# Input in quarters, weights in order of use, and reordered load queues in a seven-layer hybrid model

**Trace summary.** One profiled execution on the slowest core, in us unless ns is written; L12 is line 12 of the kernel. 1 busy time (PEld: TensorE's weight loads), 2 busy tenths in 40 slices (PEclk: granted clock), 3 DMA queues, 4 the chain that ended last, 5 costly groups with the idle time before them and its releaser, 6 DMA issues. The chain is left out here.

```text
span 3034.7 us, 68702 instructions
## 1 busy us (share of the span) xinstructions
PE 2472.5 (81%) x25105; PEld 1658.0 (55%) x25192; DVE 2081.4 (69%) x4873; ACT 1836.1 (61%) x3580; POOL 897.9 (30%) x971
## 2 busy tenths in 40 slices
PE   7888868888888698777676677768999686899998
PEld 3433326643333384444344444447888465788988
DVE  5488886677777567799898899974333344666652
ACT  2588964315445443599788898973222333667778
POOL 2233324111111322455455555530000222223223
PEclk9979988969999798899999999988999767899999
DMA  4533302243432113601222022004000656622210
GB/s 158 150 70 69 69 3 100 83 105 57 57 45 26 72 59 109 115 11 20 30 29 28 3 29 29 2 6 167 1 1 1 146 100 99 132 37 32 33 43 8
DMA packets 283034, 177.09 MB, mean 58 GB/s; under 512 B 205649, under 2 KB 242529, under 8 KB 280673
## 3 DMA queue, kind: packets, MB, share of 16 engines
q1 hardware_dynamic: 273552, 164.55, 26.0%
q10 hardware_dynamic: 9168, 8.41, 1.2%
HBM read 113.84 MB, written 54.66 MB: 56 GB/s over the span
## 5 line engine op out<-in xcount | busy, mean ns | idle before, releaser
L1364 ACT ACTIVATE ad_e<-ps,ad_nm 128x1024 f32<-128x1024 f32 (+7 forms) x512 | 383.5, 756 | 81.0 <-DVE ad_nm L1425 78.4
L1425 DVE TENSOR_REDUCE ad_nm<-ps 128x1 f32<-128x1024 f32 (+7 forms) x512 | 369.4, 748 | 36.6 <-PE ps L1293 35.8
L1398 POOL TENSOR_TENSOR ad_e<-ad_e,ad_c 128x128 f32<-128x128 f32 (+7 forms) x256 | 293.3, 1146 | 16.5 <-DVE ad_rz L1438 10.1
L663 ACT ACTIVATE ab_e<-ps 128x512 f32<-128x512 f32 (+3 forms) x384 | 167.1, 491 | 190.6 <-PE ps L578 189.4
L1291 PE MATMUL ps<-fd_k_st,fd_q_st 96*128 96x512 bf16 (+3 forms) x768 | 214.4, 340 | 70.2 <-ACT ad_e L1364 52.0
L388 PE MATMUL ps<-warm,ident_b 128*128 128x512 bf16 x425 | 139.1, 393 | 114.6 <-ACT ad_prT L1349 112.5
L1449 DVE CUSTOM_DVE_ANT_0 ad_t<-ad_e,ad_rz 128x128 f32<-128x128 f32 (+7 forms) x256 | 223.3, 872 | 4.2 <-ACT ad_pr L1372 2.4
L1391 POOL TENSOR_TENSOR ad_e<-ad_e,later_k 128x128 f32<-128x128 f32 x256 | 118.8, 464 | 355.4 <-ACT ad_e L1364 355.4
L1372 ACT ACTIVATE ad_pr<-ad_t,ad_low 128x128 f32<-128x128 f32 (+7 forms) x256 | 200.1, 782 | 0.0
L1306 PE MATMUL ps<-ident,ad_pr 128*128 128x128 f32 x1152 | 175.8, 281 | 24.0 <-ACT ad_pr L1372 24.0
L1910 POOL TENSOR_TENSOR st_it_low<-st_it,st_it_high 128x256 fp32r<-128x256 f32 x128 | 98.5, 782 | 316.9 <-ACT st_it_high L2173 311.5
(11 more groups left out here) (389 smaller groups left out, 7119.3 us busy)
## 6 DMA issues: line engine op xcount, KB each, us to landing
scr_a<-pa_parts SPq DMA_DIRECT2D x24, 512.0 KB, 2.8
fa_q_st<-scr_a SPq DMA_DIRECT2D x24, 512.0 KB, 7.9
split<-f_split SPq DMA_DIRECT2D x16, 768.0 KB, 3.9
fd_q_st<-scr_d SPq DMA_DIRECT2D x48, 256.0 KB, 8.0
g_w<-split SPq DMA_DIRECT2D x8, 1536.0 KB, 18.0
scr_d<-pd_parts SPq DMA_DIRECT2D x20, 384.0 KB, 2.7
st_w_first<-split ACTq DMA_DIRECT2D x5, 1536.0 KB, 7.3
fa_k_st<-scr_a SPq DMA_DIRECT2D x24, 256.0 KB, 8.6
```

What stands on the lines that cost most here:

```text
L663: act.activation(e[:, u % ER, h, lo:QB], m.ps[:, n4(u, h) % 3, lo:QB], ACT.Exp, scale=scale).then_inc(s_read[0], 1)
L1364: act.activation(e[:, u % EB, s, 0:L], src, ACT.Exp, bias=nm[:, u % EB, s:s + 1], accum_out=z[:, u % EB, s:s + 1]).then_inc(exped[s], 1)
L1398: pool.tensor_tensor(e[:, k, 1, 0:L], e[:, k, 1, 0:L], c[:, k:k + 1].to_broadcast([P, L]), ALU.mult).then_inc(mixed, 1)
L1425: dve.tensor_reduce(nm[:, u % EB, s:s + 1], src, AX.X, ALU.max, negate=True).then_inc(maxed[s], 1)
```

**Old kernel.**

| what | value |
|---|---|
| device time, median of 3 | 3016.36 us |
| the profiled execution's own time | 3036.48 us |
| its span | 3034.7 us |
| PE busy | 2472.5 us (81%) |
| DVE busy | 2081.4 us (69%) |
| ACT busy | 1836.1 us (61%) |
| GpSimd (POOL) busy | 897.9 us (30%) |
| longest wait of POOL st_p_og (L1940) on the store to scr_o | 18.3 us |

**Computes.**

```python
x = x + attn_softcap(layernorm(x))   # 16 heads of 32, tanh soft cap 50, rope
x = x + relu_ffn(layernorm(x))       # 256 -> 512 -> 512 -> 256
x = x + attn_plain(layernorm(x))     # 16 heads of 16, 4 kv heads, rope
x = x + relu_ffn(layernorm(x))
x = x + attn_diff(layernorm(x)):
    s = softmax(mask(q_a @ k_a.T) / 4)              # a = 0, 1
    att = softmax(mask(s[0] - lam * s[1])) @ v
    att = rms(att) * rms_w * 0.2 @ Wo
x = x + gated_ffn(layernorm(x))      # 4-bit weights, gelu(gate) * up, hidden 2048
x = x + attn_ttt(layernorm(x)):      # a scan of 64 chunks of 16 tokens
    for each chunk (q, k, v, eta):
        kh = k @ S; v_new = gradient of layernorm(kh) against v - k
        A = tril(q @ k.T) * eta
        o = q + layernorm(q @ S - A @ v_new)
        S = S - (k * eta).T @ v_new
    x_out = (rms(o * sigmoid(gate)) * norm_w) @ Wo
x = x + gated_ffn(layernorm(x))      # the same weights again
```

**Patch.** x comes in four transfers, one for four tiles; each has a semaphore that the first norm's statistics wait for, and the first block waits for none of them. In all three projections the V weights go last in the queue, and the product, the rotation and the V product wait each for their own transfers. In the differential attention the loads of odd groups wait for three more rows of tiles. In the last stage `relay` is split into its store and its load, some stores of projection blocks move ahead of relays and octets, waits for stores move back, the last three weight chunks go ahead of the second octet, y is loaded by one DMA where it was eight, and ScalarE issues the first block's targets ahead of its keys and its five weight chunks nine steps later.

```diff
--- before.py
+++ after.py
@@ -58,12 +58,14 @@
 def load_and_constants(nc, m, x_d):
 
     ph = Phase(nc, "init")
-    x_loaded, filled, made = ph.sem("x_loaded"), ph.sem("filled"), ph.sem("made")
+    filled, made = ph.sem("filled"), ph.sem("made")
     with nc.Block() as block:
         @block.sync
         def _(sp):
-            sp.dma_start(m.x[:], x_d.rearrange("b (t p) c -> p (b t) c", p=P)).then_inc(x_loaded, 16)
-            sp.wait_ge(x_loaded, 16)
+            for q in range(4):
+                b, t = q // 2, q % 2 * 4
+                sp.dma_start(m.x[:, 4 * q:4 * q + 4, :],
+                             x_d[b, t * P:(t + 4) * P, :].rearrange("(t p) c -> p t c", p=P)).then_inc(m.x_in[q], 16)
 
         @block.gpsimd
         def _(pool):
@@ -92,11 +94,13 @@
     ph.close()
 
 
-def norm_transpose(nc, m, tag, interleave=False, loads=None, high=None, low=None, pool_work=None):
+def norm_transpose(nc, m, tag, interleave=False, loads=None, high=None, low=None, pool_work=None, x_loads=None, x_in=None):
 
 
 
     ph = Phase(nc, tag)
+    if x_loads is not None:
+        ph.take_over(x_loads)
     st = ph.sb("st", [P, TILES, 6])
     mv = ph.sb("mv", [P, TILES, 2])
     rstd = ph.sb("rstd", [P, TILES])
@@ -123,6 +127,8 @@
         @block.vector
         def _(dve):
             def statistics(q):
+                if x_in is not None:
+                    dve.wait_ge(x_in[q], 16)
                 for t in range(4 * q, 4 * q + 4):
                     dve.bn_stats(st[:, t, :], m.x[:, t, :]).then_inc(stats, 1)
                 for t in range(4 * q, 4 * q + 4):
@@ -197,7 +203,7 @@
     ph.close()
 
 
-def project_rope(nc, m, tag, w_d, tiles, wv_d, kv, hd, vpad, cos_d, sin_d, scr, v_sb, first, two=False):
+def project_rope(nc, m, tag, w_d, tiles, wv_d, kv, hd, vpad, cos_d, sin_d, scr, v_sb, first, two=False, x_loads=None, x_in=None):
 
 
 
@@ -209,15 +215,15 @@
     wv = ph.sb("wv", [P, KC, kv * hd])
     cos = ph.sb("cos", [P, T])
     sin = ph.sb("sin", [P, T])
-    loaded = ph.sem("loaded")
+    loaded, table_in, wv_in = ph.sem("loaded"), ph.sem("table_in"), ph.sem("wv_in")
 
     def loads(sp):
         sp.dma_start(w[:], w_d.rearrange("(k p) n -> p k n", p=P)).then_inc(loaded, 16)
-        sp.dma_start(wv[:], wv_d.rearrange("(k p) n -> p k n", p=P)).then_inc(loaded, 16)
-        sp.dma_start(cos[:], cos_d).then_inc(loaded, 16)
-        sp.dma_start(sin[:], sin_d).then_inc(loaded, 16)
-
-    norm_transpose(nc, m, tag + "n", loads=loads)
+        sp.dma_start(cos[:], cos_d).then_inc(table_in, 16)
+        sp.dma_start(sin[:], sin_d).then_inc(table_in, 16)
+        sp.dma_start(wv[:], wv_d.rearrange("(k p) n -> p k n", p=P)).then_inc(wv_in, 16)
+
+    norm_transpose(nc, m, tag + "n", loads=loads, x_loads=x_loads, x_in=x_in)
     tc = ph.sb("tc", [P, 2, QB])
     ts = ph.sb("ts", [P, 2, QB])
     r = ph.sb("r", [P, 2, QB])
@@ -248,7 +254,7 @@
 
         @block.tensor
         def _(pe):
-            pe.wait_ge(loaded, 64)
+            pe.wait_ge(loaded, 16)
             for n, (mt, tb) in enumerate(items):
                 if n >= 2:
                     pe.wait_ge(turned, 2 * (n - 1))
@@ -258,6 +264,7 @@
                         last = pe.matmul(m.ps[:, 2 * (n % 2) + s, :], w[:, k, col:col + P],
                                          m.xnT[:, k, tb * QB:(tb + 1) * QB], start=(k == 0), stop=(k == KC - 1))
                 last.then_inc(product, 1)
+            pe.wait_ge(wv_in, 16)
             for t in range(TILES):
                 if t >= 4:
                     pe.wait_ge(v_copied, t - 3)
@@ -294,7 +301,7 @@
 
             if vpad > hd:
                 dve.memset(v_sb[:], 1.0).then_inc(padded, 1)
-            dve.wait_ge(loaded, 64)
+            dve.wait_ge(table_in, 32)
             for n in range(len(items)):
                 rotate(n)
                 if n >= 1 and not two:
@@ -1219,7 +1226,7 @@
     ph.take_over(first.ph)
     HD, U = first.hd, HG * BT
     QUADS = 2 * U // HG
-    EB = 4
+    EB, DELAY = 4, 3
     PER, ITERS = 2 * U, GB
     q_st, k_st, lv, staged, lam_loaded = first.q_st, first.k_st, first.lv, first.staged, first.lam_loaded
     v_st = ph.sb("v_st", [P, 2, BT, 32])
@@ -1269,7 +1276,7 @@
         def _(sp):
             for g in range(2 * GB):
                 if g >= 2:
-                    sp.wait_ge(valued, BT * (g - 1))
+                    sp.wait_ge(valued, BT * (g - 1) + (DELAY if g % 2 else 0))
                 j, b = g // 2, g % 2
                 if g >= 1:
                     for n in range(6):
@@ -1816,19 +1823,23 @@
     with nc.Block() as block:
         @block.sync
         def _(sp):
-            def relay(j):
+            def relay_out(j):
 
                 n = slice(j * OCT, (j + 1) * OCT)
                 sp.wait_ge(qh_copied, (j + 1) * OCT)
                 for h in range(HL):
                     sp.dma_start(a["scr_q"][:, n, :, head(h)], tb[head(h), n, :, 0:CH]).then_inc(y_out, 16)
+
+            def relay_in(j):
+
+                n = slice(j * OCT, (j + 1) * OCT)
                 if j >= 2:
                     sp.wait_ge(o_gained, 3 * (j - 1))
                 for k in range(2):
                     sp.dma_start(base_gain[:, j % 2, k], a["scr_o"][k, j]).then_inc(bg_in, 16)
                 sp.wait_ge(y_out, 16 * HL * (j + 1))
-                for k in range(OCT):
-                    sp.dma_start(y[k * CH:(k + 1) * CH, j % 2], a["scr_q"][:, j * OCT + k, :, :]).then_inc(y_in, 16)
+                sp.dma_start(y[:, j % 2].rearrange("p g x -> p (g x)"),
+                             a["scr_q"][:, n, :, :].rearrange("t n g x -> n t (g x)")).then_inc(y_in, 16)
 
             def store(j):
 
@@ -1864,25 +1875,27 @@
             was_kept(sp, 2)
             rows(sp, 1)
             keep(sp, 3)
-            was_kept(sp, 3)
-            relay(0)
+            relay_out(0)
+            keep(sp, 4)
+            relay_in(0)
             next_octet(0)
-            keep(sp, 4)
-            was_kept(sp, 4)
             keep(sp, 5)
-            was_kept(sp, 5)
+            for j in (3, 4, 5):
+                was_kept(sp, j)
             rows(sp, 2)
             keep(sp, 6)
-            was_kept(sp, 6)
-            relay(1)
-            next_octet(1)
+            relay_out(1)
             keep(sp, 7)
+            relay_in(1)
             was_kept(sp, 7)
             for c in range(FIRST, MLP // C):
                 sp.dma_start(weights(c).bitcast(F32), a["split"][c]).then_inc(w_in[c], 16)
+            next_octet(1)
+            was_kept(sp, 6)
             rows(sp, 3)
             for j in range(2, NBLK):
-                relay(j)
+                relay_out(j)
+                relay_in(j)
                 if j + 2 < NBLK:
                     next_octet(j)
                 if j >= 4:
@@ -2174,7 +2187,7 @@
                 return run
 
             def square_rows(j):
-                act.wait_ge(y_in, 16 * OCT * (j + 1))
+                act.wait_ge(y_in, 16 * (j + 1))
                 act.activation(ysq[:], y[:, j % 2], ACT.Square).then_inc(o_sq, 1)
 
             def root_rows(j):
@@ -2273,8 +2286,8 @@
             def first_loads(n):
                 if n == 0:
                     was_kept(act, 0)
+                    rows(act, 0)
                     straight(act, 0)
-                    rows(act, 0)
 
             def keep_table(n):
                 reach(act, table_kept, n)
@@ -2294,7 +2307,7 @@
                            (PRE + 5, at_block_end(root_rows)), (PRE + 10, at_block_end(root_x)), (PRE + 6, at_block_end(square_again)),
                            (DENSE, keep_high(0)), (DENSE, keep_high(1)),
                            (PRE + 8, at_block_end(copy_rows)), (PRE + 11, at_block_end(keep_high_x)),
-                           (2, load_weights)], NCH)
+                           (PRE + 1, load_weights)], NCH)
 
         @block.vector
         def _(dve):
@@ -2506,6 +2519,8 @@
         m.later_q = sb("later_q", [P, P], BF16)
         m.ps = ctx.enter_context(nc.psum_tensor("ps", [P, 8, 512], F32))
 
+        m.x_loads = Phase(nc, "x")
+        m.x_in = [m.x_loads.sem(f"in{q}") for q in range(4)]
         load_and_constants(nc, m, a["x"])
         stages = STAGES(nc, m, a, out_d)
         for n, s in enumerate(stages[:limit]):
@@ -2518,7 +2533,7 @@
             first = FirstGroup(nc, "fa", a["scr_a"], a["wo_a"], 32, 2, 512, plain=False)
             with nc.sbuf_tensor("xnT_a", [P, KC, TOK], F32) as m.xnT:
                 project_rope(nc, m, "pa", a["wqk_a"], 6, a["wv_a"], 8, 32, 32, a["cos_a"], a["sin_a"], a["scr_a"], v_sb,
-                             first, two=True)
+                             first, two=True, x_loads=m.x_loads, x_in=m.x_in)
             attention(nc, m, "aa", v_sb, first, 256.0 ** -0.5, 50.0)
 
     def ffn(tag, chunks):
```

**Predicted.** Two places were taken to decide: the first norm waiting for all of x, and the last stage's in-order sync queue. 5 + 9 + 3 = 17 us, less some 2 us of collisions, gave 3001 us, range 2987 to 3013.

**Effect.** The kernel now needs 0.66% less time.

The kernel after takes 3001.41 us (median of 10 runs, 2991.91 to 3011.12), the kernel before, run beside it, 3021.11 us (10 runs, 3016.28 to 3032.64). The ratio is 0.9934 with a 95% interval of 0.9918 to 0.995: 20 us less, 15 to 25.

The account below looks back on a forecast made before the run.

Parts of the forecast that it names:

- The front: Kernel start: with x in four transfers the first norm starts earlier and moves up whole, about 5 us gained.
- The early stores of block 4: Last stage: stores put ahead of the octet, some 20 us earlier, fill most of PE's hole from 2528 us: about 9 us.
- The first five weight loads out of the saturated stretch: Last stage, 2400 to 2440 us, DMA engines saturated and PE idle 10.4 us: five weight loads leave, about 3 us gained.
- New collisions in the last stage: Last stage: the moved weights now meet the scan's loads, some 2 us lost.
- The strongest counter-case: Last stage: late weights before second octet's loads, first five before scan's rows, each holding scan 15 us: 3028 us; slower 0.08.
- The delayed differential loads: Differential attention: the odd groups' later loads have a whole group of about 95 us of slack, so 0 us gained.

**Why the time came out as forecast, and which steps of it were wrong.**

The forecast was 3001 us (2987 to 3013) and the time 3001.41 us, but the sum was made of other terms than the measured one. It was 15 us off the 3016.36 us known then; measured are 20 us (15 to 25) off 3021.11 us.

The main cause is two removed stoppages of about the same size. The first is block 4's stores in the last stage: moved ahead of the next octet's loads alone, they made the kernel 12 us faster (ratio 0.9959, 0.9935 to 0.9983), and put back behind them in the new last stage they made it 15 us slower than before (ratio 1.005). The second is the differential attention's odd loads: made three rows later alone, they gave 17 us (ratio 0.9944, 0.9921 to 0.9967; the stage took 770.1 us where it took 782.4).

- **The front, 5 us forecast: right.** With x in quarters and the projections' loads reordered alone, the first projection started 5.0 us earlier (18.56 for 23.54 us). In the profile of the whole change it is 3.95 us (19.59), as PE took 3.65 us for 16 transposes there; two kernels with the old front had transposes as slow and started at 24.6 us, so that microsecond is scatter. In the times this part does not show: the kernel took 0.9991 of the time (0.9972 to 1.001).
- **The early stores of block 4, 9 us forecast: right.** The chain was the sync queue standing in the relay and the octet, the one p_og buffer not free, GpSimd 18.3 us in wait and PE with it. Alone they made the kernel 12 us faster (5 to 20) and shortened the last stage to 655.7 us, from 665.9 to 675.8 us in four kernels with the old one; the wait of GpSimd vanished. In the whole change it did not: 12.4 us in two waits are left.
- **The first five weight loads out of the saturated stretch, 3 us forecast: wrong.** Only two of the five were issued in that stretch, and the change left one there, so a single load of 1.5 MB went out of it. PE was busy for 29.52 of the 40 us after and for 29.44 and 29.58 before in windows 0.14 us apart: nothing gained. That load was not what filled the DMA engines, since without it the share was still 0.95, at 121 GB/s for 159. A saturated stretch says that something is too much, not that the transfer taken out is it.
- **New collisions in the last stage, 2 us forecast: too small.** The new last stage without the early stores was 15 us slower than before (interval 9 to 21). With them the second relay (the sync queue sending the scan's second octet of steps to DRAM and back) started 206.1 us after the stage's first load (208.4 with the new last stage alone), where the early stores alone had 201.3: 5 to 7 us, while the old stage scatters by 3.6 us there. The forecast let the weights meet the scan's loads; the trace shows the fifth of them beside block 5's store, whose landing was waited for 11.4 us where it was 4.7. The strongest counter-case was that late weights ahead of the second octet hold the scan; they are issued only behind the second relay, so these 5 to 7 us are not theirs. Which transfer makes the 15 us is open, as none was moved by itself. (Two holds of 15 us on top of 3001 us make 3031 us, too, and not 3028.)
- **The delayed differential loads, forecast to bring nothing: wrong, and the largest miss.** The forecast looked only at whether the loads would be late (they have a group of about 95 us of slack, and no engine waited for a DMA in this stage after the change), and not at what they collide with. At the loop's jump back PE stood still for 8.58 and 8.16 us, and the other engines with it, while 2.1 MB of loads filled the DMA engines; with the loads behind the jump the waits were 3.8 to 4.0 us in the change. With the loads one row later, still under way at the jump and ending later, they were 13.85 and 14.09 us and the kernel 12 us slower (ratio 1.004, 1.0021 to 1.0058). The waits account for 4.6 and 4.3 us; the stage as a whole got 11 us shorter (779.9 us as the mean of five profiles with undelayed loads, 782.4, 780.4, 778.4, 781.0 and 777.5; 768.7 us as the mean of two with loads three rows later), so 2 us of it have no row here, less than the 5 us by which the undelayed ones scatter.

That loads under way at the jump lengthen the standstill is shown by moving them. That PE waited for its instructions is inferred, as no kernel without a jump there was run. It is read from four things: the profile names no releaser; the place is the loop's jump; when nothing else is in the DMA engines there, the queues that the trace calls "instruction" still bring packets (0.07 MB in 16 us); and these packets move with the wait. With the loads three rows later PE stood still from 1470.7 to 1474.54 us, and such packets came at 1471.4, 1472.0, 1473.0 and 1474.4 us. In the kernel before it stood still from 1466.6 us, and between 1467.4 and 1472.0 us none came; three did from 1472.0 to 1472.4 us, when the loads drained, and two at 1475.0 us, just before PE went on at 1475.19. The Trainium skill, page "Runtime: NRT & Kernel Launch", section "Instruction fetch mechanics", says that a taken branch to a page that is not at hand makes the engine fetch it by DMA before it goes on. The traces agree: 3.4 to 4.0 us of standstill at each of the two jumps with idle DMA engines, 7.3 to 8.8 us with loads under way in the five kernels with undelayed loads, and 13.9 to 14.1 us with the loads one row later.

The parts add up to more than the whole: by the times the front gave 3 us, the delayed loads 17 and the new last stage 9, which makes 29, and by the traces 5, 11 and 13; the change gave 20 us (15 to 25). Each part's time is known to some 6 or 7 us only, which is enough to hold the difference. Stages that no part touches moved by up to 9 us between executions (the softcap attention took 322.0 to 331.4 us). That forecast and time agree to half a microsecond is chance: a term of 11 us was left out, 3 us were forecast that did not come, the collisions were larger than forecast, and the kernel before took 5 us more beside the kernel after than the median that the forecast started from.

**What to carry to other kernels.**

In a loop, look where the jump back falls: bulk loads under way at that moment made the standstill here 7 to 14 us where it was 4, so start them behind the jump, or early enough to be done. A store that frees a single buffer belongs in the queue ahead of loads that are not needed yet, since an in-order queue that waits for a later step holds the engine behind it. Before weights are moved out of a saturated stretch, see from the packets what fills it.

**What was not expected of the hardware.**

The wait at a loop's jump followed the end of the bulk loads and not its own few packets. With loads under way PE started again 2.7 us after they had drained in the kernel before (1472.5 us, PE at 1475.19), and within 1 us of their end with the loads one row later (PE at 1476.79, the DMA share 0.23 in the half microsecond from 1475.5 us). The Trainium skill, page "DMA: Bandwidth & Descriptors", section "Queues, rings and completion order", says that each DMA engine takes turns between its queues packet by packet. By that, one would expect a few packets to pass the loads soon. Here the wait grew from 3.4 to 4.0 us up to 14.1 us, and for 4.6 us of it (1467.4 to 1472.0 us) the engines moved 1168 packets of the loads and none of the instruction queues. The trace does not show when the engines asked for these packets, so whether the turns were kept stays open. The price comes with a second one: the granted clock fell to 0.50 of full speed (1.2 GHz) in the windows in which PE stood still, and it was back at 0.83 in the one from 1478 us in the kernel before.
